# Expert blocks of 128 places with stationary tokens, and an earlier load of one set of projection weights

### What does this kernel compute?

```python
xn = layernorm(x)                                  # (2, 8192, 1024)
q, k, v = xn @ Wq + bq, xn @ Wk + bk, xn @ Wv + bv # 16 heads of 64
attn = softmax(q k^T / 8) v @ Wo + bo
a = layernorm(xn + attn) * gamma + beta
p, idx = top_k(softmax(xn @ gate_w), 2)            # 8 experts
gate, up = split(xn @ gate_up_w[e])                # 1024 -> 2 x 2048
expert[e] = (silu(gate) * up) @ down_w[e]          # 2048 -> 1024
out = x + a + sum over the two chosen experts of p/sum(p) * expert[e]
```

### What does the change do?

Blocks hold 128 places, and there are 39. The tokens of a block are stationary and 512 weight columns move. The hidden units come out with tokens on partitions, so TensorE turns them by matmuls with the identity ("tr" steps), and ScalarE and VectorE copy the turned units to SBUF by turns. The ring has 18 buffers: pieces 0 to 5 of even and of odd blocks have buffers of their own, pieces 6 to 11 have one each. A piece is fetched if its expert is not that of the block which last filled its buffer: two blocks earlier for pieces 0 to 5, one for pieces 6 to 11. The third pair's projection weights (`next_weights(0)`) are issued ahead of the router's transfers, and the first three blocks of tokens are loaded during the output projection.

```diff
-BT = 256
+BT = 128
 NBK = (2 * Q + EXPERTS * (BT - 1)) // BT
-NRING = 12
+NRING = 18
 def expert_steps():
     st = []
     for b in range(NBK):
-        st.append(("gu", b, 0))
-        if b:
-            st.append(("dn", b - 1, 0))
-        st += [("gu", b, u) for u in range(1, 8)]
-    return st + [("dn", NBK - 1, 0)]
+        for u in range(8):
+            st.append(("gu", b, u))
+            if u in (2, 4, 6):
+                st.append(("tr", b, u // 2 - 1))
+            if b and u == 0:
+                st.append(("tr", b - 1, 3))
+            if b and u == 1:
+                st.append(("dn", b - 1, 0))
+    return st + [("tr", NBK - 1, 3), ("dn", NBK - 1, 0)]
...
+def ring_slot(b, pc):
+    return pc - 6 if pc >= 6 else 6 + 6 * (b % 2) + pc
+def ring_loads(b, pc):
+    return b + 1 if pc >= 6 else b // 2 + 1
...
 # GpSimd, attention stage
+            def next_weights(p):
+                E.wait_ge(t_k, gen_a(NCH * p + NCH - 1, 0) + 1)
+                E.wait_ge(t_v, NCH * (p + 1))
+                E.wait_ge(v_v, NCH * (p + 1))
+                if p == 0:
+                    E.wait_ge(t_q, OCH)
+                load_weights(p + 2)
...
             E.dma_start(out=d_xno.rearrange("(t p) d -> p t d", p=128),
                         in_=ctxb[:].rearrange("p (t d) -> p t d", t=TQ)).then_inc(d_xn, 16)
+            next_weights(0)
...
             for p in range(NP - 1):
-                if p + 2 < NP:
-                    E.wait_ge(t_k, gen_a(NCH * p + NCH - 1, 0) + 1)
-                    E.wait_ge(t_v, NCH * (p + 1))
-                    E.wait_ge(v_v, NCH * (p + 1))
-                    if p == 0:
-                        E.wait_ge(t_q, OCH)
-                    load_weights(p + 2)
+                if p and p + 2 < NP:
+                    next_weights(p)
...
 # GpSimd, expert stage
             def load_piece(i):
                 b, pc = pieces[i]
-                if i >= NRING:
-                    ob, op = pieces[i - NRING]
-                    if op < 8:
-                        E.wait_ge(t_gu, 8 * ob + op + 1)
-                    else:
-                        E.wait_ge(t_dp, 4 * ob + op - 8 + 1)
-                sl = i % NRING
+                ob = b - 1 if pc >= 6 else b - 2
+                if ob >= 0 and pc < 8:
+                    E.wait_ge(t_gu, 8 * ob + pc + 1)
+                elif ob >= 0:
+                    E.wait_ge(t_dp, 4 * ob + pc - 8 + 1)
+                sl = ring_slot(b, pc)
...
             for i in range(8, len(pieces)):
                 b, pc = pieces[i]
-                if pc == 4 and b >= 2:
+                if pc == 6 and b >= 2:
                     add_block(b - 2)
                 load_piece(i)
...
 # TensorE, expert stage
                 if kind == "gu":
...
-                    for q in range(4):
-                        o = (n % 2) * 1024 + q * BT
-                        for c in range(DC):
-                            xo = (b % 3) * DC * BT + c * BT
-                            mm = E.matmul(psA[:, o:o + BT],
-                                          ring[:, sl * 4 * D + q * D + c * 128:sl * 4 * D + q * D + c * 128 + 128],
-                                          xtb[:, xo:xo + BT], start=(q % 2 == 0 and c == 0),
-                                          stop=(q % 2 == 1 and c == DC - 1))
+                    piece = ring[sl][:].rearrange("p (q c n) -> p q c n", q=4, c=DC)
+                    for c in range(DC):
+                        xo = (b % 3) * DC * BT + c * BT
+                        mm = E.matmul(psA[:, (n % 4) * 512:(n % 4 + 1) * 512], xtb[:, xo:xo + BT],
+                                      piece[:, :, c, :], start=(c == 0), stop=(c == DC - 1))
                     mm.then_inc(t_gu, 1)
+                elif kind == "tr":
+                    ps = psK if u % 2 == 0 else psV
+                    E.wait_ge(v_hid, 8 * b + 2 * u + 2)
...
+                    for j in range(4):
+                        ho = (b % 2) * FF + (4 * u + j) * 128
+                        mm = E.matmul(ps[:, j * 128:(j + 1) * 128], hidb[:, ho:ho + 128], idn[:],
+                                      start=(j == 0), stop=(j == 3))
+                    mm.then_inc(t_tx, 1)
                 else:
-                    E.wait_ge(v_hid, 8 * (b + 1))
+                    E.wait_ge(a_hx, 2 * (b + 1))
+                    E.wait_ge(v_hx, 2 * (b + 1))
...
                         for f in range(4):
                             fc = 4 * j + f
-                            for tt in range(2):
-                                ho = (b % 2) * FC * BT + fc * BT + tt * 128
-                                for dh in range(2):
-                                    wo = sl * 4 * D + f * D + dh * 512
-                                    mm = E.matmul(acc[tt * 2 + dh], hidb[:, ho:ho + 128], ring[:, wo:wo + 512],
-                                                  start=(fc == 0), stop=(fc == FC - 1))
+                            ho = (b % 2) * FC * BT + fc * BT
+                            for dh in range(2):
+                                wo = f * D + dh * 512
+                                mm = E.matmul(psB[:, dh * 512:(dh + 1) * 512], hidT[:, ho:ho + BT],
+                                              ring[sl][:, wo:wo + 512], start=(fc == 0), stop=(fc == FC - 1))
                         mm.then_inc(t_dp, 1)
```

More of the change, by code:

```diff
@@ L51 @@
 RC_N = RC_T + TQ
-N_RO = 41
+N_RO = 40
 def expert_steps():
@@ L70, in weight_pieces, with ring_place @@
     for kind, b, u in expert_steps():
-        out += [(b, u)] if kind == "gu" else [(b, 8 + j) for j in range(4)]
-    return out
+        if kind == "gu":
+            out.append((b, u))
+        elif kind == "dn":
+            out += [(b, 8 + j) for j in range(4)]
+    return out
+def ring_slot(b, pc):
+    return pc - 6 if pc >= 6 else 6 + 6 * (b % 2) + pc
+def ring_loads(b, pc):
+    return b + 1 if pc >= 6 else b // 2 + 1
+def ring_place(sl):
+    if sl >= 12:
+        return (sl - 12) * 8192
+    return 82240 + ((sl + 6) % 12 if sl < 2 or sl >= 6 else sl + 6) * 8192
 def side_work():
@@ L189, in build_program @@
         widx = sb("widx", NBK * NPIECE, I32)
-        slots = sb("slots", 4 * NBK, F32)
-        slot_row = sb("slot_row", 2 * NBK, I32)
+        slots = sb("slots", 2 * NBK, F32)
+        slot_row = sb("slot_row", NBK, I32)
         arena = en(nc.sbuf_tensor("arena", [128, 201024], U8))
@@ L232, in build_program @@
         eb = at("eb", NBK, F32, ro + 6912)
[L233 to L238, removed]
+        same = at("same", 2 * NBK, F32, ro + 7072)
+        ebs = at("ebs", 2 * NBK, F32, ro + 7392)
+        cmpj = at("cmpj", EXPERTS * NJ, F32, ro + 7712)
+        cmpb = at("cmpb", NBK * EXPERTS, F32, ro + 8224)
+        tri = at("tri_s", 256, BF16, ro + 9472)
+        rcon = at("rcon", RC_N, F32, ro + 9984)
         chosen = at("chosen", 4 * TQ, F32, 172608)[:].rearrange("p (k t o) -> p k t o", k=2, t=TQ)
-        zero = at("zero", D, BF16, ro + 10240)
+        zero = at("zero", D, BF16, 196928)
         xown = at("xown", 2 * D, BF16, ro + 12288)
@@ L250, in build_program @@
         ctxt = at("ctxt", 2 * D, BF16, 196928)
[L252 to L256, removed]
+        xtb = at("xtb", 3 * DC * BT, BF16, 49472)
+        hidb = at("hidb", 2 * FF, BF16, 55616)
+        hidT = at("hidT", 2 * FC * BT, BF16, 63808)
+        silb = at("silb", 2 * 256, F32, 72000)
+        yst = at("yst", 2 * D, F32, 74048)
+        ring = [at("ring%d" % i, 4 * D, BF16, ring_place(i)) for i in range(NRING)]
         slots3 = slots[:].rearrange("p (b o) -> p b o", o=2)
@@ L300, in build_program @@
         t_gu = sem("t_gu")
+        t_tx = sem("t_tx")
         t_dp = sem("t_dp")
@@ L312, in build_program @@
         a_sil = sem("a_sil")
+        a_hx = sem("a_hx")
+        v_hx = sem("v_hx")
         a_y = sem("a_y")
@@ L400, in prog_sync, with load_block @@
             E.wait_ge(t_v, NP * NCH)
+            def load_block(b):
+                E.dma_start_transpose(
+                    out=xtb[:, (b % 3) * DC * BT:(b % 3 + 1) * DC * BT].rearrange("p (c n) -> p c n", c=DC),
+                    in_=d_xs[b * BT:(b + 1) * BT, :]).then_inc(d_xb[b % 3], 16)
             for t in range(TQ):
+                if t == 6:
+                    for i in range(2):
+                        E.wait_ge(d_sx[i], 16 * TQ)
+                    E.wait_ge(t_ca, 6)
+                    for b in range(3):
+                        load_block(b)
                 if t >= 2:
@@ L409, in prog_sync @@
                             in_=d_x[t * 128:(t + 1) * 128, :]).then_inc(d_o[t % 2], 16)
[L410 to L422, removed]
+            for b in range(3, NBK):
+                E.wait_ge(t_gu, 8 * (b - 2))
                 load_block(b)
             for i in range(2):
-                E.wait_ge(d_yw[i], 16 * NBK)
+                E.wait_ge(d_yw[i], 16 * ((NBK + 1 - i) // 2))
         def prog_gpsimd(E):
@@ L512, in load_piece @@
                 b, pc = pieces[i]
[L513 to L519 removed]
```

(126 more changed lines are left out.)

1 line of the change is left out of this document (removed).

### What does the profiler show before the change?

The page is one execution under the profiler, slowest core; times in us unless marked ns, Lnnn a source line. Parts: engine busy times, 40 slices in busy tenths (PEclk is TensorE's granted clock), DMA queues, the critical chain, the costliest instruction groups (busy, mean ns, idle before and its releaser), DMA issues.

```text
span 3271.1 us, 83338 instructions; the slowest of 8 cores (3240.0 to 3271.1 us)
## 1 busy us (share of the span) xinstructions
PE 3018.0 (92%) x34274; PEld 1845.9 (56%) x34274; DVE 636.8 (19%) x1105; ACT 2204.1 (67%) x2481; POOL 546.7 (17%) x581
## 2 busy tenths in 40 slices
PE   5689945999999999999999998888999999989998
PEld 3445522555555555555555554444777777766776
DVE  6721100111111111111111110445111111111111
ACT  6789945999999999999999999885111111111111
POOL 1000332000000000000000001112333333333332
PEclk9789977999999999999999999999999999999999
DMA  9856543667666656666665633113763664788210
GB/s 280 291 179 209 177 109 65 141 151 155 145 156 154 140 149 151 149 162 142 151 151 139 149 98 136 53 66 94 232 193 61 169 141 94 182 173 179 41 21 1
DMA packets 154410, 460.45 MB, mean 141 GB/s; under 512 B 85696, under 2 KB 85904, under 8 KB 112832
## 3 DMA queue, kind: packets, MB, share of 16 engines
q0 software_dynamic: 76256, 266.88, 35.5%
q1 hardware_dynamic: 77792, 188.24, 20.0%
HBM read 673.10 MB, written 174.67 MB: 259 GB/s over the span
## 4 chain that ended last, share of the span: by engine, by line
PE 80%; ACT 6%; DMA 5%; issue 4%; DVE 3%; POOL 1%; SPq 0%; DVEq 0%; POOLq 0%; ACTq 0%
PE psA L813 20%; PE psB L689 19%; PE psA L671 17%; PE psK L593 6%; PE psV L601 5%; ACT pt L892 5%; PE psB L834 5%; PE psV L834 2%; PE psK L834 2%; DMA xown<-xno 2%; DMA xst<-x 2%; PE psK L597 1%; POOL slot L474 1%; PE psK L746 1%; PE psV L746 1%
## 5 line engine op out<-in xcount | busy, mean ns | idle before, releaser
L892 ACT ACTIVATE pt<-psA 128x1024 bf16<-128x1024 f32 x2048 | 1908.3, 1053 | 139.6 <-PE psA L671 133.4
L689 PEld LDWEIGHTS psB<-vx,pt 128*128 128x128 bf16 x16384 | 613.7, 98 | 491.7 <-issue 491.6
L689 PE MATMUL psB<-vx,pt 128*128 128x65 bf16 x16384 | 861.2, 195 | 24.0 <-DVE cx L1193 18.7
L671 PE MATMUL psA<-qt,kt 64*128 64x512 bf16 x4096 | 802.9, 387 | 20.7 <-ACT pt L892 19.2
L813 PE MATMUL psA<-xtb,ring 128*128 128x256 bf16 x5888 | 653.3, 274 | 17.1 <-issue 14.6
L813 PEld LDWEIGHTS psA<-xtb,ring 128*128 128x128 bf16 x5888 | 578.8, 98 | 92.7 <-issue 18.3
L929 ACT ACTIVATE silb<-psA 128x512 f32<-128x512 f32 x184 | 109.9, 598 | 533.8 <-PE psA L813 533.8
L593 PE MATMUL psK<-xnTs,wqkv 128*128 128x512 bf16 x1024 | 371.3, 396 | 100.6 <-DMA bvr<-bv_r 82.8
L671 PEld LDWEIGHTS psA<-qt,kt 64*128 64x128 bf16 x4096 | 202.6, 92 | 416.7 <-issue 328.4
L520 POOL DMA_INDIRECT ring<-wsc,widx x276 | 275.7, 999 | 590.4 <-PE psA L813 341.5
L601 PE MATMUL psV<-wqkv,xnTs 128*128 128x128 bf16 x4096 | 368.2, 220 | 2.9 <-issue 2.9
(11 more groups left out here) (178 smaller groups left out, 1184.3 us busy)
## 6 DMA issues: line engine op xcount, KB each, us to landing
xnTs<-xnT SPq DMA_DIRECT2D x112, 1024.0 KB, 7.0
wsc<-gate_up POOLq DMA_DIRECT2D x64, 1024.0 KB, 9.2
xst<-x SPq DMA_DIRECT2D x64, 512.0 KB, 14.2
wsc<-down POOLq DMA_DIRECT2D x32, 1024.0 KB, 8.8
xnT<-xnTs SPq DMA_DIRECT2D x16, 1024.0 KB, 10.3
xs<-zero POOLq DMA_DIRECT2D x1, 11776.0 KB, 51.3
xre<-x SPq DMA_DIRECT2D x16, 512.0 KB, 3.6
out<-outst POOLq DMA_DIRECT2D x16, 512.0 KB, 3.4
```

Source lines behind the costliest of these rows:

```text
L671: mm = E.matmul(psA[:, o:o + 512], kt[p % 2][hh * 64:hh * 64 + 64, kc * 128:(kc + 1) * 128], qt_[p % 2][hh * 64:hh * 64 + 64, qb * 512:(qb ...
L689: mm = E.matmul(psB[:, hh * 512 + j * 65:hh * 512 + j * 65 + 65], pt[:, po:po + 128], vx[p % 2][:, vo:vo + 65], start=(kc == 0 and j == 0) ...
L892: E.activation(pt[:, (g % 4) * 1024:(g % 4 + 1) * 1024], psA[:, (g % 2) * 1024:(g % 2 + 1) * 1024], AF.Exp, bias=EXP_BIAS, scale=0.125).th ...
```

### How long did it take before?

| | |
|---|---|
| time, median of 3 runs (lowest to highest) | 3321.32 us (3263.89 to 3417.2) |
| profiled execution, its own time | 3272.65 us |
| its span, slowest core | 3271.1 us |
| spans of the 8 cores | 3240.0 to 3271.1 us |
| granted clock, cores' means | 0.972 to 0.976 |
| TensorE busy | 3018.0 us (92%) |
| ScalarE busy | 2204.1 us (67%) |
| VectorE busy | 636.8 us (19%) |
| GpSimd busy | 546.7 us (17%) |
| DMA moved | 460.45 MB, mean 141 GB/s |

### What was predicted before the run?

The prediction took TensorE as idle 82.8 us in attention, waiting for a weight set, and as full in the expert stage. From 3273, minus 80, minus 93, plus 20 was given as 3080; forecast 3075 us, between 3025 and 3150.

### What happened to the run time?

Slower: a run takes 0.78% more time than it did.

| | before | after |
|---|---|---|
| median | 3293.78 us (4 runs) | 3300.76 us (4 runs) |
| profiled execution | 3272.65 us | 3295.15 us |
| spans of cores 0 to 3 | 3254.7 to 3262.7 us | 3199.4 to 3214.9 us |
| spans of cores 4 to 7 | 3240.0 to 3271.1 us | 3249.7 to 3293.6 us |

The ratio after to before is 1.0078, 95% interval 1.0043 to 1.0114: slower, by under 2%. Some executions of every kernel have one or both dies at a lower granted clock and take longer; the ratio leaves these out, and so is not the quotient of the medians. The median of before is over four runs now, one more than ahead of the change. Cores 0 to 3 became faster by 44 to 63 us and cores 4 to 7 slower by 3 to 40 us, and the slowest core is the time.

What follows compares the result with a forecast made beforehand.

Steps and rivals of the forecast that it cites:

- bursts of weights: Expert stage: fetching 18 pieces of 1 MB instead of 12 may hold TensorE at each of seven expert changes: plus 20 us.
- The matmul sum: Expert stage: 39 blocks at 22.4 us, 874 us in all, for 23 at 42 us, 967 us: 93 us less.
- The attention term: Attention, before the projection at L593: issuing the bvr weights ahead of the router's transfers removes an 82.8 us wait: minus 80 us.
- The way to the other side: Expert stage: late weight pieces at every change and gaps in the block chain undo all: 3280 us; within 2% had 0.05.
- block chain: Expert stage: turn, copy and down projection leave 5 us open in each of 39 blocks, some 200 us.

### Why was the prediction wrong?

The prediction took 80 us off attention and 93 us off the expert stage, added 20 us for bursts of weights, and put the time at 3075 us. The sum itself was added up wrongly: 3273 - 80 - 93 + 20 is 3120, not the 3080 that it gave; so its forecast lay 45 us under its own terms. Measured was a ratio of 1.0078, with the slowest core of the profile at 3293.6 us: the gain was eaten by two costs of the new ring of weight buffers, neither of them in the matmuls.

**The matmul sum was right.** A block was put at 22.4 us (64 + 32 matmuls of 512 columns and 16 turning ones). Undisturbed blocks take 22.0 us, 859 us for 39, where 23 old blocks of 41.8 us took 960 us.

**Transfers that move nothing were in no term at all, and set the end.** The kernel asks for all 12 pieces of every block and lets an index past the end drop those already there. Each such transfer still made 144 small packets, and there are 324 of them in 39 blocks (468 issues less 144 that fetch). They come in runs, 1.3 to 1.7 us apart. Behind such a run the engines of the cores of one die, called the late die here, see each other's semaphore updates up to some 3 us late, in nearly every block, and a block takes 24 to 25 us. With every transfer issued and none moving anything from the third block on, that die's expert stage took 959 to 1020 us; with none issued, 891 to 894 us on both dies; with all issued but a third of them spaced to one per gate unit, 893 to 899 us, with blocks of 22.0 us, where on the same chip the changed kernel's own order gave blocks of 24.1 to 25.4 us. So it is their crowding that costs, and not their number. The kernel before issued 276 ring transfers, empty ones among them, at a median distance of 3.5 us where the changed kernel has 1.3 us; its blocks took 41.8 us on both dies. In the changed kernel, with the refetch on top, the late die took 1001 to 1038 us, more than the 977 to 997 us of any core before. On the slowest core the experts start 18 us earlier than on the slowest of before, and then need 40 us more. This is the main cause of the measured outcome: the refetch alone would have cost all of the expert stage's gain, and the late semaphores put the slowest core behind.

**The refetch was mis-sized: 85 us, not 20.** The prediction compared 18 MB, 61 us at the rate of a busy slice, with the five blocks of an expert, 110 us, and concluded that the mean suffices. But buffers come free late. When the down projection of the old expert's last block has gone through, eight pieces are issued in a row, behind four that went just before; TensorE wants them within about a block. Each of seven changes cost some 12 us more than a block. With the second copy of the gate and up pieces 0 to 5 left out, 12 MB at a change, no wait for weights was left, and the expert stage of the die without late semaphores took 891 to 896 us; with it, 975 to 984 us. So doubled buffers for half the pieces, in a block that passes twice as fast, cost what the fewer places had gained.

**The attention term was a third of what was said.** The prediction read 82.8 us of waiting for the third pair's projection weights on the slowest core, saw nothing else in that hole, and took 80 us off. With the earlier weights alone the kernel took 0.9916 of the time (0.9884 to 0.9949), 28 us less, and no core gained the 80 us. On the late die, cores 0 to 3 there, a second stall lay in the same place: ScalarE waits for 42 us on nothing that the trace names while GpSimd scatters 32 transfers of small rows. Its cores ended at 3235 to 3252 us and set the time. In the kernel before, three of cores 0 to 3 show the stall already (ScalarE idle for 38 to 40 us, with no releaser named); the core that the prediction read is on the other die. There the wait was the hole, as predicted: with the earlier weights core 7 was 81.7 us ahead behind it. But casts of expert weights and other loads then filled the DMA engines (share 1.00 for 0.67 between 572 and 660 us), TensorE worked 77.36 of 88 us for 85.43 before, and the experts started only 50.1 us earlier; these cores ended at 3210 to 3218 us. That the full DMA engines are what slowed TensorE is argued, not shown. With the scatter spread over time the second stall was gone, but the casts started later, filled the DMA engines again, and the kernel took 3370.62 us; so the price of the scatter by itself stays open.

**The way to the other side was half seen.** The prediction's worst case was late weights and a block chain that leaves 5 us open, 3280 us; by its own terms, added up right, some 3320 us. It gave 0.05 to a time within 2% of before, where the result lies. Late weights were one of the two causes; the chain was sound, and what left 2 to 3 us open in each block was the semaphores.

### What carries over to other kernels?

Count what a conditional transfer costs when its condition is false: a ring that issues everything and lets the index drop it makes a load of packets that grows with the number of blocks, so smaller blocks multiply it and crowd it; space such issues, or don't make them. A buffer scheme is priced by the burst between the moment that the buffers come free and the moment that the data is wanted, not by the mean over the stage. And look at all cores before a stall is put down to one wait: a wait that ends last hides those beneath it, and the slowest core may change. A gain of time in one stage also moves what is issued behind it, and that can collide with something else.

### What did the runs show of the hardware?

The delay, in the expert blocks or as the second stall in attention, came on one die only: on cores 0 to 3 in the four experiments that ran on one chip, on cores 4 to 7 in the two that ran on another (the scatter spread over time, and the empty transfers spaced) and in the changed kernel. The profile of the kernel before shows the stall in attention on cores 0 to 3. On which chips these two ran is not on record, and a comparison of them core by core may set a late die against one that is not. As far as the experiments go, which die is late went with the chip and not with the kernel.

The late die's traces also hold fewer records of semaphore updates: 20,581 on core 5 of the changed kernel for 24,873 on core 1, with the same program. Of the 4,292 that are missing 4,041 are completions of DMA transfers. Missing records alone do not cost the time: with the empty transfers spaced, core 5 had 20,365 for 25,037 on core 1, and its die lost under 10 us in the expert stage. Whether the crowded updates themselves came late or the writing of their records held them up, no run here tells.

The Trainium skill, page "NOTIFIC — the notification-queue block", section 7.1, says that a full record queue, by its setting, drops the new record, overwrites the oldest or stalls the one that makes them. No run here shows which of these, if any, was at work.

A transfer of 128 rows makes 144 packets whether it moves 1 MB or nothing: dropping 444 empty transfers took 63,936 packets of 4 bytes away, and the kernel that fetches 144 pieces and the one that fetches 18 both have 173,938 packets. The Trainium skill, page "DMA: Bandwidth & Descriptors", section "Why a DMA increments its semaphore by 16 and not by 1", says that each of 16 engines ends its share with a write of +1 to the semaphore; 128 + 16 is the number found, so the trace agrees.
